# An LSTM in two halves: A's cell and h moved ahead of B's work on VectorE and ScalarE, and four more matmuls of B issued early

**Profile.** One profiled execution on the slowest core, in us unless ns is written; L12 is line 12 of the kernel. 1 busy time (PEld: TensorE's weight loads), 2 busy tenths in 40 slices (PEclk: granted clock), 3 DMA queues, 4 the chain that ended last, 5 costly groups with the idle time before them and its releaser, 6 DMA issues.

```text
span 1972.6 us, 156983 instructions
## 1 busy us (share of the span) xinstructions
PE 1440.0 (73%) x67598; PEld 1097.5 (56%) x67598; DVE 1405.1 (71%) x7860; ACT 942.7 (48%) x3846; POOL 1.2 (0%) x9
## 2 busy tenths in 40 slices
PE   2577777777777777777777777777777777777764
PEld 1355555555555555555555555555555555555554
DVE  6477777777777777777777777777777777776665
ACT  2344454454444454544444444545444444444443
POOL 0000000000000000000000000000000000000000
PEclk9799999999999999999999999999999999999999
DMA  7311111111111121111111111111111111111110
GB/s 253 79 33 44 43 43 52 43 47 38 42 51 44 43 53 39 38 52 43 47 49 43 41 39 37 48 37 39 41 37 42 43 37 46 36 36 48 39 28 11
DMA packets 79681, 93.78 MB, mean 48 GB/s; under 512 B 4760, under 2 KB 70296, under 8 KB 78496
## 3 DMA queue, kind: packets, MB, share of 16 engines
q1 hardware_dynamic: 79648, 93.36, 17.7%
HBM read 17.84 MB, written 8.39 MB: 13 GB/s over the span
## 4 chain that ended last, share of the span: by engine, by line
PE 52%; DVE 31%; ACT 7%; issue 6%; SPq 3%; DMA 1%; DVEq 0%; ACTq 0%
PE rec L348 52%; DVE products L762 9%; DVE turned L747 8%; ACT gates L524 7%; DVE summed L754 4%; DVE h_win L785 4%; DVE h_win L777 2%; DVE gates L770 2%; DVE h_now L778 2%; SPq L254 2%; DMA x_rows<-in_x_dram 1%; SPq L270 0%; DMA seeds<-staged 0%; SPq L259 0%; SPq L250 0%
## 5 line engine op out<-in xcount | busy, mean ns | idle before, releaser
L348 PE MATMUL rec<-wh_parts,h_win 128*32 128x128 f16 x65536 | 1012.9, 219 | 478.3 <-DVE h_win L785 467.3
L348 PEld LDWEIGHTS rec<-wh_parts,h_win 128*32 128x32 f16 x65536 | 937.2, 97 | 655.2 <-issue 649.7
L524 ACT ACTIVATE gates<-summed 128x64 f32<-128x64 f32 x1024 | 262.4, 256 | 516.8 <-DVE summed L754 516.8
L747 DVE STREAM_TRANSPOSE turned<-rec 128x128 f32<-128x128 f32 x1024 | 324.4, 317 | 162.6 <-PE rec L348 114.2
L538 ACT ACTIVATE b_raw_then_rows<-h_win 128x64 f16 (+1 forms) x512 | 249.1, 487 | 319.5 <-DVE h_win L785 319.3
L762 DVE SCALAR_TENSOR_TENSOR products<-gates 128x48 f32<-128x48 f32 x1024 | 208.7, 204 | 120.9 <-ACT gates L524 120.9
L481 ACT ACTIVATE rec<-seeds 128x128 f32 (+1 forms) x1026 | 269.7, 263 | 15.5 <-DVE seeds L739 15.5
L530 ACT ACTIVATE tanh_c<-gates 128x16 f32<-128x16 f32 x1024 | 211.9, 207 | 131.8 <-DVE gates L770 131.8
L754 DVE TENSOR_TENSOR summed<-turned 128x64 f32<-128x64 f32 x1024 | 228.2, 223 | 17.4
L777 DVE TENSOR_TENSOR h_win<-products,tanh_c 128x16 f16<-128x16 f32 x1024 | 180.3, 176 | 78.7 <-ACT tanh_c L530 76.3
L335 PE MATMUL p_proj<-wx_hi,xt_hi 128*128 (+1 forms) x500 | 196.1, 392 | 4.8 <-DVE staged L623 4.8
(11 more groups left out here) (111 smaller groups left out, 357.9 us busy)
## 6 DMA issues: line engine op xcount, KB each, us to landing
seeds<-staged SPq DMA_DIRECT2D x512, 128.0 KB
x_rows<-in_x_dram SPq DMA_DIRECT2D x32, 256.0 KB
out_dram<-b_raw_then_rows SPq DMA_DIRECT2D x32, 256.0 KB
seeds<-in_L_cond_Wx_dram SPq DMA_DIRECT2D x4, 1024.0 KB, 7.7
seeds<-in_L_cond_Wh_dram SPq DMA_DIRECT2D x4, 1024.0 KB, 20.6
b_raw_then_rows<-in_L_cond_b_dram SPq DMA_DIRECT2D x1, 1024.0 KB, 25.0
h_rows<-in_cond_dram SPq DMA_DIRECT2D x1, 16.0 KB
```

Of the source, the lines that this page charges most:

```text
L348: m = nc.tensor.matmul(to[j * ROWS:(j + 1) * ROWS, :].rearrange("p (g f) -> p g f", g=GATES), window(win, k, q), by_gate(w)[:, k, :, q * C ...
L524: nc.scalar.activation(gates[cut][:, 0:GATES * GC], summed[cut][:, :], ACT.Tanh, scale=unit_reg).then_inc(s_gates[cut], 1)
L747: nc.vector.transpose(turned[u % 2][:, cut * GATES:(cut + 1) * GATES, :], rec[cut][:, 0:HALF].rearrange("p (g f) -> p g f", g=GATES)).then ...
```

**Old kernel.**

- time, median of 3: 1970.0 us
- profiled execution: its time, its span: 1974.35 us, 1972.6 us
- TensorE busy (matmul): 1440.0 us, 73%
- VectorE busy: 1405.1 us, 71%
- ScalarE busy: 942.7 us, 48%
- recurrent matmuls, line 348: 1012.9 us, idle before them 478.3 us, of which 467.3 for the split of h (line 785)
- chain that ended last: TensorE 52%, VectorE 31%, ScalarE 7%, issue 6%
- mean granted TensorE clock: 0.992

**Task.**

```python
xW = jnp.einsum('ntd,dg->ntg', x, Wx) + b          # x is 8 x 512 x 512
def step(carry, xw_t):
    prev_h, prev_c = carry
    a = xw_t + prev_h @ Wh                           # Wh is 512 x 2048
    i = sigmoid(a[:, :Hd]); f = sigmoid(a[:, Hd:2 * Hd])
    o = sigmoid(a[:, 2 * Hd:3 * Hd]); g = tanh(a[:, 3 * Hd:])
    next_c = f * prev_c + i * g
    next_h = o * tanh(next_c)
    return (next_h, next_c), next_h
return x + hs                                        # h of all steps
```

**Change tried.** Three lists are reordered. On VectorE A's new cell goes ahead of B's sum, and A's h (two products) ahead of B's products; A's split goes behind B's products and ahead of B's cell. On ScalarE the tanh of A's cell goes ahead of the tanh of B's gates. On TensorE four more matmuls of B (chunk 2, first of its two tiles, high part of Wh), which need A's h alone, go ahead of the wait for B's h, so that 20 of B's stand there and 52 in all. No work is added or left out.

```diff
-            def recur(to, cut, win, chunks, first=False):
+            def recur(to, cut, win, chunks, first=False, tiles=range(Q), parts=(wh_hi, wh_lo)):
                 for k in chunks:
-                    for q in range(Q):
-                        for i, w in enumerate((wh_hi, wh_lo)):
+                    for q in tiles:
+                        for w in parts:
                             for j in range(QUADS):
...
                         pe.wait_ge(s_seeded[1], steps)
                         recur(sums[1], 1, h_in, (0,))
+                        recur(sums[1], 1, h_in, (2,), tiles=(0,), parts=(wh_hi,))
 
                         pe.wait_ge(s_h[1], steps)
                         recur(sums[0], 0, h_in, (1, 3)).then_inc(s_rec[0], 1)
-                        recur(sums[1], 1, h_in, (2, 1, 3)).then_inc(s_rec[1], 1)
+                        recur(sums[1], 1, h_in, (2,), tiles=(0,), parts=(wh_lo,))
+                        recur(sums[1], 1, h_in, (2,), tiles=(1,))
+                        recur(sums[1], 1, h_in, (1, 3)).then_inc(s_rec[1], 1)
...
                         tanh_gates(0, turn)
                         seed(0, step + 1)
+                        tanh_cell(0, turn)
                         tanh_gates(1, turn)
-                        tanh_cell(0, turn)
                         seed(1, step + 1)
                         tanh_cell(1, turn)
...
                 turn_gates(1, turn, u)
                 cell_products(0, turn)
+                new_cell(0, turn)
                 sum_gates(1, turn, u)
-                new_cell(0, turn)
+                new_h(0, turn, u)
                 cell_products(1, turn)
-                new_h(0, turn, u)
+                split_h(0, turn, u)
                 new_cell(1, turn)
-                split_h(0, turn, u)
                 new_h(1, turn, u)
                 split_h(1, turn, u)
```

**Outcome.** Change in run time: +1.6%.

The changed kernel took 2001.6 us (median of 5 runs, 2000.07 to 2003.24) against 1969.93 us before: a ratio of 1.0163, 95% interval 1.0149 to 1.0176. It is slower by 31.7 us, or 0.062 us in each of 512 steps. The profiled execution has a span of 1998.3 us and a mean granted TensorE clock of 0.994, against 1972.6 us and 0.992 before, so the clock does not explain the difference.

A forecast was written before the change was run, and what follows sets the result against it. The prediction took the recurrence to bound the kernel: a second ring through B of 3.77 us, 0.11 longer than 3.66, makes 56 us over 511 steps, giving 2025 us, range 1988 to 2050.

The forecast's parts named there:

- A's ring: Loop of one step through A's new h: 128 matmuls, B's transpose to products, A's split; 3.66 us before, forecast 3.65.
- the other side: Case that B's h lands inside the 52 matmuls, so A's ring rules: 1963 us; chance of faster 0.11.
- B's ring: From B's h through A's transpose, products and cell, B's sum, products and split, to a matmul: 3.77 us a step.
- the extra operations of VectorE: In steps where VectorE has an extra operation between B's split and A's next transpose, a little may be added; no size.

**Why the forecast was right in direction, and where its size was off.**

The main cause, stated outright: the new order on VectorE makes B's h late. (The split of a half's h is the operation that hands it to TensorE.) B's split comes 0.87 us after A's, not 0.62. By the medians of the two traces (0.63 and 0.87 us) 0.17 us of that is B's own delay, counted from A's products: B's sum now stands behind A's cell and starts 0.34 us after A's products, not 0.12, and of these 0.22 us the last link gives 0.05 back, as A's h no longer stands between B's products and B's split. The other 0.07 us is A's split, which comes earlier. ScalarE's new order does not show in it, though no run changes that list alone: B's gates start 0.25 us after B's sum, as before. The matmuls that need A's h alone cover 0.72 us, TensorE stands still for 0.06 us in each step, and a ring through B's h sets the step at 3.69 us instead of 3.65, which makes 17 us of the loss. (It is less than the 0.06 us, as A's ring without the hole takes 3.62 us.) Some 14 us more stand in the steps in which VectorE's side work no longer fits between B's late split and A's next transpose.

With the new orders on VectorE and ScalarE and the old order of the matmuls the kernel took 1998.82 us, against 2001.6 us with all three lists changed and 1969.93 us before. With B's h handed over about 0.2 us earlier, by leaving out its low part, the changed kernel took 1950.61 us; the same omission in the kernel before took 1966.7 us, 0.2% less than before.

Point by point:

- That A's ring would gain little because four more matmuls and B's products stand in it: the gain was small, as said. A's ring was put at 3.65 us; with B's lateness taken away the step was 3.62 us, 0.03 less. The forecast's price for the other side, 1963 us if B's h came in time, was therefore too high; the run that took the lateness away read 1950.61 us, of which some 4 us are the omitted operation, by what it was worth in the kernel before.
- That B's split would come 0.86 us after A's, and that TensorE would wait: right; 0.87 us, and a 0.06 us hole ahead of the 53rd matmul.
- The sum of B's ring, 3.77 us: this is the step that was mis-sized. It measured 3.69 us. All terms but one held within 0.01 us or so (A's transpose to its products 0.91 forecast, 0.90 measured; B's sum to its products 0.54 and 0.55; products to split 0.99 and 0.99). The one that failed is the handover from the start of B's split to the first matmul that needs it. It was priced at 0.32 us from A's split, after which TensorE starts from idle. After B's split it is 0.23 us: the matmul starts 0.78 us behind the start of the step's run of matmuls, the split 0.55. That is 0.09 us a step, some 45 us in 511 steps.
- That the extra operations of VectorE ahead of A's next transpose would add "a little": right in kind, but they are not small. They make about 14 of the 31.7 us by the step distances. Cutting the evacuation of the projection and the output addition short took 10.5 us off the loss, and cutting them in the kernel before changed nothing that can be measured (1968.23 us, ratio 0.9977 to 1.0002). Behind the start of the run of matmuls B's split came 0.25 us later (0.30 to 0.55 us) and A's transpose 0.12 us later (1.35 to 1.47 us), so the distance between them shrank from 1.05 to 0.92 us. The evacuation ends 1.08 us behind the split (0.33 us to its start, 0.75 us of its own), and a transpose that waited for it started 0.08 us ahead of its end: 1.05 us were just enough for it, and 0.92 are not.
- The predicted 2025 us was 23 us too high: the ring was forecast too long by some 40 us, and the side operations, for which no price was set, gave part of it back. That the time lies inside the stated range owes something to luck: the ring alone would have given some 1987 us, just below its lower bound of 1988 (an estimate: 0.034 us in 511 steps on top of 1969.93 us).

One thing the forecast counted only as a delay of A's sums in the new order: the four extra matmuls cost by themselves in the old order. Alone they took 1991.9 us against 1968.34 us, because A's products, and with them B's sum behind them in VectorE's list, start 0.04 us later and that list had 0.01 us to spare (B's sum stood 0.36 us behind B's transpose, A's sum 0.35 behind A's). In the new order B's lateness hides them.

**What to carry to other kernels.**

In a recurrence of two halves, write down one ring for each half and give each half's work its place in every in-order list. Putting one half first on VectorE pushes the other half back by the wait that the first brings along: here B's sum moved back by 0.22 us behind A's products and the two halves of h 0.25 us apart, for 0.03 us gained in A's ring. VectorE overlaps operations that do not wait for each other (h's second product starts 0.10 us after the first, which takes 0.18), while a dependent one starts 0.20 us after a source of 0.17 us, so B's sum between A's products and A's cell, as the old order had it, filled time that would otherwise be a wait: A's cell starts 0.25 us after A's products with it and 0.24 us without it. The Trainium skill, page "VectorE: DVE Perf Modes", section "The DRAIN you can't avoid", says of the pipeline flush behind each operation that "A next op that is not held starts earlier"; the 0.10 us against 0.18 us here agree. Where work beside the chain stands between two links of it, measure its room before moving either link.

**What the runs showed of the hardware that was not expected.**

A matmul that waits behind others for a semaphore started 0.23 us after the start of the VectorE operation that releases it (an operation of 0.18 us), while the first matmul of a step, after 0.8 to 1 us of idle, started 0.32 us after the start of the same kind of operation. By the semaphore records of the changed kernel 0.06 us of the 0.09 us lies between the semaphore's update and the load of the weights (0.10 and 0.04 us), and 0.03 us between that load and its matmul (0.03 and 0.00 us). Two things differ together: TensorE is idle in one case and at work in the other, and ahead of a step's first matmul the kernel waits for two semaphores, the seeds' and A's h's, the second of them by an instruction of its own in the trace, while the wait for B's h stands on the weight load itself. The seeds had been in place for 1.17 us. No run here parts the two, so the cause stays open.

In the new order TensorE's list also took up the delay without making it good: four matmuls more or fewer ahead of the wait left the moment of the next link, A's transpose 1.47 us after the start of the step's run of matmuls, where it was. In the old order, where TensorE did not wait for B, the same four moved it from 1.35 to 1.40 us.
